# Which half tiles a two-layer graph and expert kernel stores, keeps and computes anew

## The diff under test

Ten half tiles, all used in pass 0, are stored instead of eight of pass 0 and three of pass 1; all ten are fetched in pass 3, none in pass 2. The ten kept ones stand at every second place of pass 1 from its second unit; their sensitivity work on VectorE and ScalarE begins nine units into pass 1, where before it followed right behind each one's use. In pass 2 the three LATE half tiles come right after the kept ones, then 10, 11 and 12, which are loaded and computed there. The parameters are issued from ScalarE's queue instead of SyncE's, and the two fills are cut into two pieces each and issued at units 5, 8, 11 and 14 of pass 1 instead of 6 and 18. The combine steps beside pass 2 move up by up to three units.

```diff
--- before.py
+++ after.py
@@ -33,26 +33,28 @@
     NS = 14
     KEEP = 10
     HALF = (0, 1, 1, 0)
-    SAVED = [list(range(HT, HT + 8)), [10, 11, 12]]
+    SAVED = list(range(HT, HT + 10))
     LATE = [13, 14, 15]
-    own0 = list(range(8, HT)) + list(range(T - 8, T))
-    own3 = list(range(HT)) + list(range(T - 8, T))
+    own0 = list(range(8, HT)) + list(range(T - 6, T))
+    own3 = list(range(HT)) + list(range(T - 6, T))
     ORDER = [list(range(8)), [], [], []]
-    for i in range(8):
-        ORDER[0] += [SAVED[0][i], own0[2 * i], own0[2 * i + 1]]
-        ORDER[3] += [SAVED[0][i], own3[3 * i], own3[3 * i + 1], own3[3 * i + 2]]
-    for i, t in enumerate(SAVED[1] + list(range(KEEP))):
-        ORDER[1] += [t, HT + i]
-    ORDER[1] += list(range(HT + 13, T)) + LATE
-    ORDER[2] = list(range(HT)) + list(range(HT, T))
+    for i in range(24):
+        ORDER[0].append(SAVED.pop(0) if i in (0, 2, 4, 7, 9, 12, 14, 16, 19, 21) else own0.pop(0))
+    SAVED = [t for t in ORDER[0] if HT <= t < HT + 10]
+    for i in range(T):
+        ORDER[3].append(SAVED[i // 3] if i % 3 == 0 and i < 30 else own3.pop(0))
+    for i in range(KEEP):
+        ORDER[1] += [HT + i, i]
+    ORDER[1] += list(range(HT + KEEP, T)) + [10, 11, 12] + LATE
+    ORDER[2] = list(range(KEEP)) + LATE + [10, 11, 12] + list(range(HT, T))
     UNITS = [(p, t) for p in range(4) for t in ORDER[p]]
     kept = [T + ORDER[1].index(t) for t in list(range(KEEP)) + LATE]
-    NK = len(kept)
-    kept_at = {2 * T + t: T + ORDER[1].index(t) for t in list(range(KEEP)) + LATE}
-    stored_by = {(HALF[p], t): p * T + ORDER[p].index(t) for p in (0, 1) for t in SAVED[p]}
-    fetched = [p >= 2 and (HALF[p], t) in stored_by for p, t in UNITS]
-    EARLY = sorted(list(stored_by.values()) + kept[:KEEP])
+    kept_at = {2 * T + i: u for i, u in enumerate(kept)}
+    stored_by = {(0, t): ORDER[0].index(t) for t in SAVED}
+    fetched = [p == 3 and t in SAVED for p, t in UNITS]
+    EARLY = list(stored_by.values()) + kept[:KEEP]
     NE = len(EARLY)
+    NP = len(stored_by)
     SENS = EARLY + [u for u in range(2 * T + KEEP, 4 * T) if not fetched[u]]
 
 
@@ -358,13 +360,16 @@
                 sp.dma_start(ys_d[g % 2][b * SL:(b + 1) * SL, :].rearrange("(p s) d -> p s d", p=P),
                              yb[n % NY][:, :, :]).then_inc(y_sent[n % NY], 16)
 
-            def fill(i):
+            def fill(i, part):
+                n = NBLK * SL * D // P
                 v = xs_d[i].rearrange("(p s) d -> p (s d)", p=P)
                 z = hT[1][:, :, :].rearrange("p c d -> p (c d)")
-                w = NBLK * SL // BK * BK
-                sp.dma_start(v[:, 0:w].rearrange("p (c d) -> p c d", d=BK),
-                             z.unsqueeze(1).to_broadcast([P, w // BK, BK])).then_inc(filled, 16)
-                sp.dma_start(v[:, w:NBLK * SL], z[:, 0:NBLK * SL - w]).then_inc(filled, 16)
+                w = n // BK * BK // 2 // BK * BK
+                a, b = (0, w) if part == 0 else (w, n // BK * BK)
+                sp.dma_start(v[:, a:b].rearrange("p (c d) -> p c d", d=BK),
+                             z.unsqueeze(1).to_broadcast([P, (b - a) // BK, BK])).then_inc(filled, 16)
+                if part:
+                    sp.dma_start(v[:, b:n], z[:, 0:n - b]).then_inc(filled, 16)
 
             def experts(g):
                 bias_load(g, 0)
@@ -394,19 +399,17 @@
             load_x(4)
             for u in range(4, 8):
                 load_unit(u)
-            sp.wait_ge(consts, 13)
-            for dst, src in params:
-                sp.dma_start(dst, src).then_inc(params_in, 16)
             for u in range(8, 2 * T):
                 load_unit(u)
-                if u in (T + 6, T + 18):
-                    fill((u - T - 6) // 12)
+                if u == T - 2:
+                    sp.wait_ge(consts, 12)
+                if u in (T + 5, T + 8, T + 11, T + 14):
+                    fill((u - T - 5) // 6, (u - T - 5) // 3 % 2)
             load_weights(0)
             experts(0)
             experts(1)
-            for u in range(2 * T + KEEP, 4 * T):
-                if u not in kept_at:
-                    load_unit(u)
+            for u in range(2 * T + len(kept), 4 * T):
+                load_unit(u)
             load_weights(1)
             experts(2)
             experts(3)
@@ -433,12 +436,12 @@
             pool.memset(upper[:, :], 1.0).then_inc(consts, 1)
             pool.memset(ones[:, :], 1.0).then_inc(consts, 1)
             pool.memset(tiny[:, :], TINY).then_inc(consts, 1)
+            pool.memset(Klast, 0.0).then_inc(consts, 1)
             power(CH0[1], CH[1], 1)
             pool.memset(minus2[:, :], -2.0).then_inc(consts, 1)
             pool.memset(euler[:, :], 2.718281828459045).then_inc(consts, 1)
             pool.memset(carry[:, :, :], 1.0).then_inc(consts, 1)
             power(CH0[2], CH[2], 2)
-            pool.memset(Klast, 0.0).then_inc(consts, 1)
             pool.memset(hT[1][:, :, :], 0.0).then_inc(consts, 1)
             pool.wait_ge(consts, 12)
             pool.memset(carry[:, :, 0:1], 0.0).then_inc(consts, 1)
@@ -465,7 +468,7 @@
             def send_rows(g):
                 pool.wait_ge(slots_ready, g + 1)
                 if g < 2:
-                    pool.wait_ge(filled, 32 * (g + 1))
+                    pool.wait_ge(filled, 16 * 6)
                 for k in range(2):
                     for j in range(HT):
                         pool.indirect_dma_start(
@@ -838,13 +841,19 @@
             first_norm(4)
             diagonal(6)
             diagonal(7)
-            dve.wait_ge(params_in, 16 * len(params))
-            nc.vector.tensor_tensor(Kx[:, 0:D], Kx[:, 0:D], Klast, ALU.subtract).then_inc(kx_ready, 1)
-            nc.vector.tensor_copy(Kx[:, D:D + 1], ident[:, P - 1:P]).then_inc(kx_ready, 1)
-            nc.vector.tensor_tensor(brt[1][:, :], brt[1][:, :], gb_bc[:, :], ALU.add).then_inc(kx_ready, 1)
-            for u in range(8, 2 * T):
-                diagonal(u)
-                r = u - 4 - T
+            for u in range(4, 2 * T):
+                r = u - T
+                if u - 1 in EARLY[:NP]:
+                    mask(EARLY.index(u - 1))
+                if u - 3 in EARLY[:NP]:
+                    squared(EARLY.index(u - 3))
+                if u + 4 < 2 * T:
+                    diagonal(u + 4)
+                if r == -4:
+                    dve.wait_ge(params_in, 16 * len(params))
+                    nc.vector.tensor_tensor(Kx[:, 0:D], Kx[:, 0:D], Klast, ALU.subtract).then_inc(kx_ready, 1)
+                    nc.vector.tensor_copy(Kx[:, D:D + 1], ident[:, P - 1:P]).then_inc(kx_ready, 1)
+                    nc.vector.tensor_tensor(brt[1][:, :], brt[1][:, :], gb_bc[:, :], ALU.add).then_inc(kx_ready, 1)
                 if r == 0:
                     evacuate(0)
                 if r in (2, 3, 4, 5):
@@ -861,12 +870,10 @@
                     place(0)
                     bias_rows(0)
                     gates(0)
-                if u >= 12 and u - 4 in EARLY:
-                    k = EARLY.index(u - 4)
-                    mask(k)
-                    if k:
-                        squared(k - 1)
-            squared(NE - 1)
+                if r >= 9 and r % 2 and (r - 9) // 2 < KEEP:
+                    mask(NP + (r - 9) // 2)
+                if r >= 11 and r % 2 and (r - 11) // 2 < KEEP:
+                    squared(NP + (r - 11) // 2)
             evacuate(1)
 
             def experts(g, extra):
@@ -928,16 +935,16 @@
                     message_out(0, 3)
                 while i < SENS[k] - 2 * T - 1:
                     i += 1
-                    if i in (18, 21, 25, 28):
-                        message_out(1, (18, 21, 25, 28).index(i))
-                    if i in (14, 17, 21, 24):
-                        combine_first(1, (14, 17, 21, 24).index(i))
-                        combine_second(1, (14, 17, 21, 24).index(i))
-                        combine_stats(1, (14, 17, 21, 24).index(i))
-                    if i in (16, 19, 23, 26):
-                        normalise("C", 1, (16, 19, 23, 26).index(i))
-                    if i in (17, 20, 24, 27):
-                        columns_out("C", 1, (17, 20, 24, 27).index(i))
+                    if i in (15, 18, 22, 26):
+                        message_out(1, (15, 18, 22, 26).index(i))
+                    if i in (11, 14, 18, 22):
+                        combine_first(1, (11, 14, 18, 22).index(i))
+                        combine_second(1, (11, 14, 18, 22).index(i))
+                        combine_stats(1, (11, 14, 18, 22).index(i))
+                    if i in (13, 16, 20, 24):
+                        normalise("C", 1, (13, 16, 20, 24).index(i))
+                    if i in (14, 17, 21, 25):
+                        columns_out("C", 1, (14, 17, 21, 25).index(i))
                     if i == 32:
                         evacuate(2)
                     if i in (34, 36, 38, 40):
@@ -1028,7 +1035,7 @@
                     return
```

(27 more changed lines are left out.)

## The computation

```python
x = x + _L0_gnn_ref(_layernorm(x), adj, ...)   # scale * (adj @ x + beta * x) @ kernel + bias
x = x + _L0_ffn_ref(_layernorm(x), ...)        # 8 experts, top 2, gelu
x = x + _L1_gnn_ref(_layernorm(x), adj, ...)   # below
x = x + _L1_ffn_ref(_layernorm(x), ...)        # 8 experts, top 2, relu

def _L1_gnn_ref(z, dist_matrix, W, B):
    msg = z @ W + B
    sens = exp(-(1.0 / dist_matrix - 1.0) ** 2 / (2.0 * 0.5 * 0.5))
    weights = where(dist_matrix < 1.0, sens, 0.0)
    return weights @ msg
```

## The kernel as it stood

| | value |
|---|---|
| median of three runs | 922.56 us |
| profiled execution, its own time | 924.62 us |
| span of its trace | 922.9 us |
| granted TensorE clock, mean | 0.901 |
| busy: TensorE | 722.6 us (78%) |
| busy: VectorE | 521.9 us (57%) |
| busy: ScalarE | 497.2 us (54%) |
| busy: GpSimd | 387.8 us (42%) |
| DMA | 204.42 MB, mean 222 GB/s |

### Its profile

How to read it: one execution, slowest core, us unless ns; L and a number is a source line. 1 busy time by engine, 2 the same in 40 slices (tenths; PEclk the granted TensorE clock), 3 DMA queues, 4 the chain that set the end, 5 groups by cost and what they waited for, 6 DMA issues and landing times.

```text
span 922.9 us, 10064 instructions
## 1 busy us (share of the span) xinstructions
PE 722.6 (78%) x2720; PEld 430.7 (47%) x2720; DVE 521.9 (57%) x1050; ACT 497.2 (54%) x481; POOL 387.8 (42%) x311
## 2 busy tenths in 40 slices
PE   6899996579998882599869999789898888269700
PEld 2344443334446872488334444344343687158600
DVE  5344456348734450267779898899976345015411
ACT  0046655626854551145699898989799344023200
POOL 3100000014881057744869700130588205775275
PEclk9999998679999996699979999989999899669955
DMA  9699999576574454486856978647821255447622
GB/s 356 257 424 419 426 420 424 239 276 220 179 268 139 138 171 141 119 223 191 320 172 212 323 249 276 214 143 250 302 74 37 88 164 170 132 122 231 213 63 74
DMA packets 86663, 204.42 MB, mean 222 GB/s; under 512 B 13779, under 2 KB 61650, under 8 KB 70226
## 3 DMA queue, kind: packets, MB, share of 16 engines
q1 hardware_dynamic: 63586, 163.40, 50.1%
q10 hardware_dynamic: 14832, 23.60, 7.3%
q0 software_dynamic: 8192, 16.79, 5.7%
HBM read 163.63 MB, written 40.11 MB: 221 GB/s over the span
## 4 chain that ended last, share of the span: by engine, by line
PE 40%; POOL 14%; DVE 11%; issue 11%; ACT 9%; DMA 9%; SPq 5%; POOLq 1%; ACTq 0%; DVEq 0%
PE bank L1159 24%; POOL AG L487 8%; PE bank L1262 6%; POOL xs_d L471 5%; PE bank L1274 4%; ACT slot L1010 3%; DVE slot L581 3%; DMA xb<-xs_d 3%; ACT slot L1012 3%; ACT slot L1024 2%; DMA slot<-in_adj_t 2%; DVE slot L586 2%; SPq L399 2%; PE bank L1243 2%; PE bank L1210 2%
## 5 line engine op out<-in xcount | busy, mean ns | idle before, releaser
L1159 PE MATMUL bank<-slot,XS 128*128 128x512 f32 x1024 | 468.6, 616 | 21.3 <-DVE slot L569 9.2
L1159 PEld LDWEIGHTS bank<-slot,XS 128*128 128x128 f32 x1024 | 199.7, 199 | 266.2 <-issue 238.8
L1010 ACT ACTIVATE slot<-slot,tiny 128x2048 f32<-128x2048 f32 x64 | 127.6, 1994 | 149.1 <-DVE slot L581 149.1
L471 POOL DMA_INDIRECT xs_d<-XNR,sli x128 | 167.1, 1305 | 66.1 <-issue 45.7
L487 POOL DMA_INDIRECT AG<-ys_d,sli x128 | 160.6, 1255 | 69.4 <-issue 37.4
L581 DVE SCALAR_TENSOR_TENSOR slot<-slot 128x2048 f32<-128x2048 f32 x64 | 146.2, 2285 | 74.9 <-PE bank L1159 71.7
L430 POOL TENSOR_TENSOR rs<-ve,nhalf 128x4 f32<-128x4 f32 (+1 forms) x29 | 45.8, 1579 | 304.3 <-DVE ve L537 304.2
L586 DVE SCALAR_TENSOR_TENSOR slot<-slot 128x2048 f32<-128x2048 f32 x64 | 146.3, 2286 | 24.7 <-ACT slot L1012 24.7
L1038 ACT ACTIVATE hT<-bank,b1s 128x256 f32<-128x256 f32 x184 | 77.1, 470 | 152.7 <-PE bank L1262 152.7
L1024 ACT ACTIVATE slot<-slot,minus 128x2048 f32<-128x2048 f32 x64 | 127.2, 1987 | 0.9 <-DVE slot L586 0.9
L1012 ACT ACTIVATE slot<-slot 128x2048 f32<-128x2048 f32 x64 | 122.3, 1911 | 2.0
(11 more groups left out here) (102 smaller groups left out, 349.1 us busy)
## 6 DMA issues: line engine op xcount, KB each, us to landing
slot<-in_adj_t SPq DMA_DIRECT2D x104, 1024.0 KB, 6.1
xb<-xs_d ACTq DMA_DIRECT2D x92, 128.0 KB, 3.3
ys_d<-yb SPq DMA_DIRECT2D x92, 128.0 KB
sens_d<-slot ACTq DMA_DIRECT2D x11, 1024.0 KB, 9.3
slot<-sens_d SPq DMA_DIRECT2D x11, 1024.0 KB, 4.8
w1x<-in_w1a SPq DMA_DIRECT2D x46, 128.0 KB, 3.2
w1x<-in_w1b SPq DMA_DIRECT2D x46, 128.0 KB, 2.7
xs_d<-hT SPq DMA_DIRECT2D x2, 2816.0 KB, 15.4
```

What stands on the lines that cost most here:

```text
L471: pool.indirect_dma_start(out=xs_d[g % 2], out_offset=bass.IndirectOffsetOnAxis(ap=sli[g][:, k, j:j + 1], axis=0), in_=XNR[:, j, :], in_of ...
L1010: nc.scalar.activation(v, v, ACT.Ln, bias=tiny[:, :]).then_inc(logged, 1)
L1159: ins = nc.tensor.matmul(bank[:, 4 * (p % 2) + b, :], XS[:, t, :], slots[s][:, b * BK:(b + 1) * BK], start=i == 0, stop=i == T - 1)
```

## Forecast, written ahead of the run

The prediction took TensorE as the first stage's floor, 220 us for 64 half tiles plus the first front's small products. It summed 922.6 - 8 - 12 + 3 + 3 to about 908 and said 907 us, range 893 to 921.

## Timing with the edit

Run time stayed within half a per cent, up by 0.36%.

The changed kernel took 927.0 us in the median of 20 runs (919.78 to 930.07), the kernel before 922.43 us in as many (918.92 to 927.4): ratio 1.0036, 95% interval 1.002 to 1.0052. It is a little slower.

What follows compares the result with a forecast made beforehand.

Steps and rivals of the forecast that it cites:

- The step that failed: First stage: issuing the parameters from ScalarE's queue, idle then, instead of SyncE's was to gain 8 us of 13.7.
- the rest of the change: Everything but the parameter issue: 12 us gained in the first front, 3 us lost to fills and buffers, 3 us later.
- The front's gain: From 120 to 200 us: no sensitivity work in the second pass's first nine units returns 12 of 25 idle TensorE us.
- The four buffers: Second pass: only four buffers left for the last twelve units; together with the fills, 3 us against the gain.
- the price of the fills: Second pass: fills come earlier and in four pieces; together with the four buffers, 3 us against the gain.
- The late half tile: Second pair of passes: 44 half tiles computed for 43, 5.9 us of ScalarE's steps, charged 3 us net.
- The rival that I named: Loads fall behind TensorE, early gain 6 us, late half tile 5.9 us plus 5 of waits: 928 us; slower had 0.08.

## Afterwards

### Why the prediction was wrong

I predicted 907 us, faster by 15.5 (the terms of my sum give 908.6); the kernel became 0.36% slower, 927.0 us against 922.43.

**The main cause: the parameters' issue on ScalarE's queue is not free; it holds ScalarE for over 70 us.** The step that failed was that on ScalarE's queue the issue "costs nothing while ScalarE is idle", a gain of 8 us. In the changed kernel one issue took 15.74 us and the next 39.30 us, the last ended at 79.5 us, and ScalarE's first logarithm started at 79.6 us instead of 54.4. VectorE waited for it, TensorE waited 18.3 us for VectorE, and pass 0 ended at 143 us instead of 124.5. With the parameters alone put back on SyncE's queue the kernel took 910.25 us, 16.7 us less: a term that I counted as 8 us gained was 16.7 lost, and without it the rest of the change, for which I had counted 6 us, makes the kernel 1.55% faster than before, some 14 us. With the parameters left on ScalarE's queue and only the two transfers over 127 partitions split into 112 and 15, it took 902.7 us, and the issue ended at 17.2 us.

The trace shows how slowly the two transfers drained: while the fourth issue held ScalarE for 39.30 us, its queue moved 126 rows of 512 bytes, one every 0.34 us in the median, beside the loads on SyncE's queue (418 GB/s in all); a row itself took 0.028 us. With the split, 669 packets went in 13 us beside the loads. So the slow drain is seen; what makes the issue wait for it is not. By the Trainium skill (DMA: Bandwidth & Descriptors, "Why a DMA increments its semaphore by 16 and not by 1") the number of DMA engines of such a transfer is the largest divisor of the partition count up to 16, so that 127 partitions go to one engine and 112 to sixteen; rows that go one after the other and the fall of the issue's end from 79.5 to 17.2 us agree, though no view here shows the single engine. The Trainium skill (DMA: Bandwidth & Descriptors, "Issuing engines are not separate DMA queues") says that issuing from several engines concurrently only saves the time of the issue; here it saved SyncE's 19.1 us and cost ScalarE 72.7.

The profile before held a warning. SyncE's 11.14 us were one issue of 0.5 KB right behind a transfer over 127 partitions, while most of the small issues after them took 0.43 us each (SyncE in the kernel before):

```profile
17.33 0.31 SPq L399 DMA_DIRECT2D Kx<-in_kern  x1
17.68 11.14 SPq L399 DMA_DIRECT2D Kx<-in_bias  x1
...
31.73 0.43 SPq L399 DMA_DIRECT2D Bm<-in_bm  x1
```

I read the length as the price of issuing and did not ask what that one issue waited for. Had it not blocked on ScalarE's queue, the 8 us would have been near: 902.7 us with the split against 910.25 on SyncE's queue is 7.5 us (6.5 by the ratios to the kernel before), though the intervals of the two ratios (0.9724 to 0.9827 and 0.9819 to 0.9871) overlap a little.

**The front's gain came where I put it and was larger.** I counted 12 us for keeping the first nine units of pass 1, beside which the first front (graph rows, layer norm, router) runs, free of sensitivity work. Pass 1 took 157.4 us before, 127.0 and 134.1 us in two profiles of the changed kernel, and 135.9 and 132.5 us with the parameters on SyncE's queue and with the two transfers split: 21 to 25 us there. TensorE's busy time from 160 to 200 us rose from 23.68 us to 40 and 37.41 in the two profiles, and the granted clock from 0.76 to 1.00 and 0.91. The fills, the buffers and the stores changed in pass 1 too, and no run moves the sensitivity work back alone, so how much of the gain is the front's is not shown.

**The four buffers cost nothing; the price of the fills is open.** I set 3 us against the gain for the zero fills, which come earlier and in pieces, and for the four buffers left at the end of pass 1. The last 19 products of pass 1 run 3.43 us apart, as before, so four buffers suffice. At the start of pass 1 VectorE waits 8.46 or 12.65 us for one load that is under way together with the zero fills; this stop and the lower clock behind it are where the changed kernel's two profiles (920.79 and 927.36 us) part. That the fills are what delays the load is not shown, and what their new place costs was not measured alone.

**The late half tile was mis-sized: I looked at the count and not at the place of the work.** I charged 3 us for 44 half tiles instead of 43 that are computed in passes 2 and 3. But all stored half tiles now belong to the first half, so pass 2 has 22 to compute instead of 19 and pass 3 has 22 instead of 24. From the first logarithm to the end of pass 2 it takes 147.7 us instead of 135.3, while pass 3 takes 140.5 instead of 146.3: 6.6 us on balance. The last seven products of pass 2 end 5.87 us apart on average, near the 5.9 us that ScalarE's three steps take for a half tile, where before they were 3.79 us apart; one of the seven gaps, of 11.2 us, holds a wait of 4.79 us for VectorE. ScalarE is busy 41.78 of 42 us there, and TensorE waits for it before four of its last five half tiles (window and TensorE of the second profile):

```profile
540.00:582.00 42.00, 31.57 (x71) 13.64 (x70) 35.79 (x22) 41.78 (x23) 0.00 (x0) 0.88 0.53 186
```

```profile
560.90 3.70 PE L1173 MATMUL bank<-slot,XS 128*128 128x512 f32 x8 [1.26 <-ACT slot L1031]
566.63 5.40 PE L1173 MATMUL bank<-slot,XS 128*128 128x512 f32 x8 [2.03 <-ACT slot L1031]
572.35 3.70 PE L1173 MATMUL bank<-slot,XS 128*128 128x512 f32 x8 [0.33 <-ACT slot L1031]
578.08 7.13 PE L1173 MATMUL bank<-slot,XS 128*128 128x512 f32 x16 [2.03 <-ACT slot L1031]
```

With three half tiles at the end of pass 2 left uncomputed the time from the first logarithm to the end of pass 2 was 139.8 us and the kernel's 917.31, 6 to 8 us less by the ratios to the kernel before, which shows that the computing of half tiles set that end. VectorE's steps of the three fell away with ScalarE's; that ScalarE's are the ones that count is read from its 41.78 busy us, against 35.79 of VectorE's. The other 4.5 us (139.8 against 135.3, with 19 half tiles in both) are not explained by a run.

**The rival that I named had a time near the truth and the wrong mechanism.** It said 928 us, by loads that fall behind because of ten stores and four buffers. In pass 0 the ten stores cost nothing that shows: with the parameters on SyncE's queue it ended at 124.7 us, against 124.5 before with eight. Only the part on the late half tile, 5.9 us and more instead of my 3, was nearer: passes 2 and 3 lost 6.6 us. That the total came within 1 us of 928 is luck.

### What to carry to other kernels

An engine that issues a DMA can be held by it, and everything behind it in its list with it: before small transfers move to the queue of an engine that computes, read how long each single issue took, and look at the shape of the transfer ahead of a long one. Give transfers a partition count with a large divisor; two transfers over 127 rows, split into 112 and 15, gave back 22 to 24 us here. When work is moved between two passes, count what each pass has to compute and not the sum, because the two ends need not balance: here three half tiles more cost pass 2 12.4 us, and two fewer gave pass 3 back 5.8.

### What the runs showed that was not expected

- A later, harmless transfer pays: the 128-row `Wm` took 39.30 us to issue, behind two 127-row transfers of 63.5 KB each; with those two split it took 0.43 us.
- Eight or ten stores of 1 MB beside pass 0 made no difference that the trace shows to its end (124.5 and, with the parameters on SyncE's queue, 124.7 us), although the transfers ran at some 420 GB/s from 40 to 160 us in both.
- The 32 scatters on GpSimd took longer beside VectorE's passes over half tiles: in the changed kernel's second profile the 23 that overlapped such a pass took 1897 ns in the median, the other nine 978 to 980 ns. With three half tiles of pass 3 left uncomputed 14 overlapped one, and the median of all 32 was 979 ns instead of 1888. The last one then started 53 instead of 58.6 us after the first.
